# The whole last-node count moved between expert tiles 16 and 17, and the nodes' own scores moved ahead of the first scan

## The chip, the cores and the metric

The kernel runs on one core of one Trainium2 chip. The metric is the device time of one execution in microseconds (us), lower is better.

## The reference

The model is a small vision tower. 64 images of 96 x 96 become 64 tokens of 64 features each (a wavelet transform, a resize, a linear map), a class token is put in front, and four state-space layers run over the 65 tokens. That gives 64 x 65 = 4160 rows, which the last part takes as nodes of a graph:

```python
h = (x_flat @ W_gat).reshape(M, HEADS, NUM_EXPERTS)
src = jnp.concatenate([edge_index[0], loops])
dst = jnp.concatenate([edge_index[1], loops])
e = leaky_relu(a_src[src] + a_dst[dst], 0.2)
ee = exp(e - segment_max(e, dst)[dst])
alpha = ee / (segment_sum(ee, dst)[dst] + 1e-16)
agg = segment_sum(h[src] * alpha, dst) + b_gat
scores = _layernorm(agg, ln_gamma, ln_beta).reshape(M, HEADS, NUM_EXPERTS).mean(1)
topk_s, topk_i = top_k(scores, TOP_K); w = softmax(topk_s)
for ei in range(NUM_EXPERTS):              # 4 experts, 64 -> 128 -> 64
    g = jnp.where(topk_i == ei, w, 0.0).sum(-1)
    hh = gelu(x @ W1[ei] + b1[ei]); out = out + g[..., None] * (hh @ W2[ei] + b2[ei])
```

There are 262144 edges with random ends up to 16383, and indices past the last node are clamped to it. So most edges start at the last node, and for those only their number per destination matters: this is the **last-node count**. The other edges are few and are gathered one by one.

## The kernel before

Each engine runs its own list of instructions in order; semaphores join the lists. The first half (to about 300 us) makes the tokens and runs the layers. What follows is the part that the change touches. The page calls ScalarE ACT, VectorE DVE, TensorE PE, GpSimd POOL and SyncE's queue SPq.

**Expert tiles.** The four experts are applied to all nodes before anyone knows which are wanted: 4 x 9 = 36 tiles of up to 512 node rows, every ninth a short one of 128 (k = 8, 17, 26, 35). `expert_tile` (TensorE) multiplies tile k by `w1` (L637) and tile k-1 by `w2` (L646). `expert_act` (ScalarE) applies Gelu (L685) and copies the result of tile k-1 into one of four staging buffers (L670). `expert_store` (SyncE) writes it to the table `ye_tab` in HBM (L697, L701), one tile after the other. When all 36 are stored, SyncE loads the four tables back by node, 1056 KB each (L1745).

**The last-node count.** VectorE keeps the 528 wanted edge columns (`keep_last`, which ends with the codes of L1456). Each column is then spread into indicator rows and multiplied on TensorE into a table of counts. 240 columns are spread by ScalarE in three pieces (`count_steps_act`, L553, 66 instructions a piece; TensorE's part is L579, 80 products a piece). 288 are spread by VectorE in three pieces (`count_side_dve`: L534, L513, L515; TensorE's part is L565, 96 products a piece). VectorE has one buffer for this, so its piece i waits until TensorE has counted piece i-1. `steps_to_counts_act` and `steps_to_counts_pe` finish the table `hsum` (L587, L590, L600). SyncE stores it and loads it back by node as `lastc` (L1748, L1750).

**The graph.** GpSimd gathers the source rows of 192 edge columns per partition, the first 128 under one semaphore (L912). VectorE puts each destination's score to its edges (`chunk_dst`, L1567, 33 instructions), then scans: `scan_scores` (L1572 on) asks ScalarE for exponentials, and `scan_sums` (to L1602) ends with the scanned rows. SyncE stores them (L1755), and then GpSimd gathers the rows at which each node's edges end (L995), 17 columns for the upper part of the slots and 16 for the lower. `graph_start` (L1289 to L1316) makes each node's own score and that of the last node: it needs `lastc`, asks ScalarE for one Exp (L1843), and goes on when that is done. `add_bias` (L1320) needs the loaded expert tables. The second scan, of columns 128 to 191, follows. `chunk_merge` (L1612) with the upper rows, the gates and the weighted sum of the experts end in the first store of the result, and the same for the lower part in the last.

What sets the order is the text of the lists alone. Before the change VectorE's piece 1 of the count stands between the segment places and `chunk_dst`, and its piece 2 in the middle of `chunk_dst`; TensorE and ScalarE have all 36 tiles ahead of the first column of the count.

## Time and profile before

| | |
|---|---|
| median of 3 runs | 617.16 us (616.95 to 618.75) |
| the profiled execution | 613.87 us, its span 611.9 us |
| VectorE busy | 494.5 us, 81% |
| TensorE busy | 353.2 us, 58% |
| GpSimd busy | 359.3 us, 59% |
| ScalarE busy | 247.3 us, 40% |

The span runs from the first to the last instruction of the profiled execution; 1.97 us lie around it. The rows further down come from this one execution. Start times in them are from the start of the span.

### The profile page before, as it was taken

How to read it: one execution, taken by the hardware profiler on the slowest of the kernel's cores; microseconds unless marked ns; L12 is line 12 of the kernel's file. 1: busy time of each engine (PE TensorE's matmuls, PEld its weight loads, DVE VectorE, ACT ScalarE, POOL GpSimd, SP SyncE). 2: the span in 40 equal slices, each digit the busy share in tenths (PEclk: the TensorE clock that was granted, in tenths of full speed). 3: DMA queues.
4: the chain of work that ended last, by engine and by line, in shares of the span. 5: the costliest groups of instructions: out<-in, count | busy, mean ns of one | idle time of the engine just before them, and what ended most of it. 6: DMA issues, size and time to landing. Idle time of an engine off the chain costs nothing.

```text
span 611.9 us, 7984 instructions
## 1 busy us (share of the span) xinstructions
PE 353.2 (58%) x2188; PEld 269.7 (44%) x2188; DVE 494.5 (81%) x1577; ACT 247.3 (40%) x604; POOL 359.3 (59%) x551
## 2 busy tenths in 40 slices
PE   0668988755456656408789999999816640000000
PEld 0662358755455646408646555565716640000000
DVE  4997889699999999997778999900199998597886
ACT  0112011043585848457523222222699961001422
POOL 3070000699999999910047777777767777186710
PEclk9998555766859787858855555555658555555555
DMA  9500000020000000002053332333201119702110
GB/s 261 118 3 1 0 2 1 36 104 1 0 2 1 1 2 0 2 1 55 18 141 52 46 44 40 44 45 45 38 9 11 12 11 256 143 8 59 11 39 34
DMA packets 39146, 25.93 MB, mean 42 GB/s; under 512 B 33130, under 2 KB 37179, under 8 KB 37815
## 3 DMA queue, kind: packets, MB, share of 16 engines
q1 hardware_dynamic: 31047, 22.68, 13.6%
q0 software_dynamic: 6304, 2.43, 6.1%
q10 hardware_dynamic: 1744, 0.25, 0.3%
q8 instruction: 18, 0.29, 0.2%
q14 instruction: 33, 0.27, 0.2%
HBM read 13.99 MB, written 11.35 MB: 41 GB/s over the span
## 4 chain that ended last, share of the span: by engine, by line
PE 34%; DVE 33%; ACT 14%; DMA 6%; DVEq 5%; POOL 3%; issue 3%; SPq 0%; ACTq 0%; POOLq 0%
PE wide L637 11%; ACT spread_room L553 10%; PE wide L646 10%; DVE oh L1221 9%; PE wide L1940 4%; POOL key L995 3%; DMA last_tab<-hsum 3%; DVE xc L887 3%; DVE s L884 2%; DVE key L1070 2%; DVE u L897 2%; PE bank L751 2%; DVE s L891 1%; DVE key L1066 1%; ACT sq L709 1%
## 5 line engine op out<-in xcount | busy, mean ns | idle before, releaser
L912 POOL DMA_INDIRECT late<-node_tab,srci x164 | 157.5, 960 | 101.9 <-issue 101.9
L646 PEld LDWEIGHTS wide<-w,oh 128*128 128x128 f32 x264 | 58.8, 327 | 48.4 <-issue 46.0
L935 POOL TENSOR_SCALAR spread_room<-spread_room,key 128x128 f16<-128x128 f16 x160 | 77.6, 505 | 1.6 <-issue 1.6
L637 PE MATMUL wide<-uT,w 64*128 64x512 f32 (+1 forms) x72 | 67.4, 1067 | 1.2 <-DVEq L2059 1.2
L932 POOL TENSOR_SCALAR late<-spread_room,key 128x128 f16<-128x128 f16 x160 | 66.1, 433 | 2.0 <-issue 2.0
L646 PE MATMUL wide<-w,oh 128*128 128x64 f32 x264 | 65.5, 428 | 0.8 <-ACT oh L685 0.8
L718 PE MATMUL wide<-eye,u 128*128 128x128 f32 x112 | 24.2, 401 | 71.3 <-DVE u L897 63.7
L553 ACT ACTIVATE spread_room<-wlin,iota 128x160 bf16<-128x160 bf16 x198 | 63.2, 414 | 0.0
L1221 DVE SCALAR_TENSOR_TENSOR oh<-iota,late 128x128 f16<-128x128 f32 x160 | 58.3, 428 | 0.0
L718 PEld LDWEIGHTS wide<-eye,u 128*128 128x128 f32 x112 | 21.2, 213 | 73.4 <-DVE u L897 65.6
L685 ACT ACTIVATE oh<-wide,b1c 128x512 f32<-128x512 f32 (+1 forms) x36 | 23.3, 651 | 57.5 <-PE wide L637 57.5
L918 POOL TENSOR_SCALAR key<-tabs 128x160 f32<-128x160 f32 x1 | 0.3, 324 | 69.0 <-PE bank L763 69.0
L534 DVE COPY bank<-wlin 128x96 f32<-128x96 f32 x3 | 0.8, 261 | 43.8 <-PE bank L565 43.5
L1567 DVE COPY_PREDICATED late<-tabs,bank 128x768 f32<-128x768 uint16 x33 | 33.8, 1025 | 2.8 <-issue 0.5
L579 PE MATMUL bank<-spread_room 128*66 128x65 bf16 x240 | 15.8, 251 | 33.2 <-ACT spread_room L553 33.2
L1926 PE MATMUL wide<-waver,spread_room 96*96 96x32 f32 x128 | 20.7, 348 | 20.6 <-DMA pick<-c_pick 20.6
L513 DVE TENSOR_SCALAR spread_room<-bank 128x192 bf16<-128x192 bf16 x192 | 31.9, 245 | 0.2
L995 POOL DMA_INDIRECT key<-scan_tab,upperi x17 | 22.0, 1294 | 16.6 <-DMA scan_tab<-late 11.7
L579 PEld LDWEIGHTS bank<-spread_room 128*66 128x66 bf16 x240 | 15.4, 159 | 33.8 <-ACT spread_room L553 33.8
L1926 PEld LDWEIGHTS wide<-waver,spread_room 96*96 96x96 f32 x128 | 20.6, 280 | 20.6 <-DMA pick<-c_pick 20.6
L670 ACT ACTIVATE oh<-wide 128x256 f32<-128x256 f32 (+1 forms) x36 | 13.1, 365 | 40.3 <-PE wide L646 40.3
L611 ACT ACTIVATE key<-halves,key 128x193 f16<-128x193 f16 x80 | 28.6, 443 | 0.6 <-PE bank L789 0.6
(354 smaller groups left out, 942.9 us busy)
## 6 DMA issues: line engine op xcount, KB each, us to landing
spread_room<-ye_tab SPq DMA_DIRECT2D x4, 1056.0 KB, 11.8
ye_tab<-oh SPq DMA_DIRECT2D x64, 64.0 KB
late<-node_tab,srci POOLq DMA_INDIRECT x164, 3.0
spread_room<-in_x SPq DMA_DIRECT2D x4, 576.0 KB, 9.9
late<-in_edge_index SPq DMA_DIRECT2D x2, 1024.0 KB, 6.2
tab_save<-tabs SPq DMA_DIRECT2D x1, 2048.0 KB, 6.3
scan_tab<-late SPq DMA_DIRECT2D x1, 1536.0 KB, 6.6
h<-h_tab SPq DMA_DIRECT2D x1, 1056.0 KB
```

The lines of the kernel that those rows point to most:

```text
L513: v.tensor_scalar(hl[:, d], codes, d + 0.5, None, ALU.is_equal)
L553: m = act.activation(hl[:, d], codes, ACT.Sign, bias=iota[:, d:d + 1], scale=-1.0)
L637: pe.matmul(wide[:, (k % 2) * 512:(k % 2) * 512 + n], w1[lo:lo + 64, e, :], rhs, start=True, stop=True).then_inc(hid_mm, 1)
L646: last = pe.matmul(wide[:, (2 + b) * 512 + H * r4:(2 + b) * 512 + H * r4 + H], hidT[:, b, P * r4:P * r4 + P], w2[:, e, :], start=True, sto ...
L718: last = (pe.transpose(wide[:, 128 * i:128 * i + 128], u[:, 2 * i:2 * i + 2, :], eye[:, :]) if i < 16 else pe.transpose(wide[0:64, 2048:20 ...
L912: pool.indirect_dma_start(gath[:, l, :], None, node_tab, bass.IndirectOffsetOnAxis(ap=srci[:, l:l + 1], axis=0)).then_inc(signal, 16)
L932: pool.tensor_scalar(lo_rows_[:, j, :], hi_rows[:, j, :], klo[:, c + j:c + j + 1], 0.0, ALU.mult, ALU.add)
L935: pool.tensor_scalar(hi_rows[:, j, :], hi_rows[:, j, :], khi[:, c + j:c + j + 1], 0.0, ALU.mult, ALU.add)
L995: pool.indirect_dma_start(seg[:, k, :], None, table, bass.IndirectOffsetOnAxis(ap=index, axis=0))\
L1221: v.scalar_tensor_tensor(unused[:, j, :], iota[:, 0:P], cls[:, j:j + 1], base[:, :], ALU.is_equal, ALU.mult, accum_out=ranks[:, j:j + 1])
L1567: v.copy_predicated(adst[:, :, :], mid(place_m[:, s, :].bitcast(U16), HEADS), bc(node_dst[:, s, :], CW))
L1926: last = pe.matmul(wide[0:SIDE, (i % 4) * 512 + 32 * k:(i % 4) * 512 + 32 * k + 32], xs[:, 4 * i + k, :], waver[:, :], start=True, stop=True)
```

## The change

TensorE and ScalarE now do passes 0 to 16 of the tile loop (`FIRST_TILES = 17`), then all three pieces of the count with `steps_to_counts`, then passes 17 to 36. SyncE stores tiles 0 to 15, then waits for `hsum`, stores it and loads `lastc`, then goes on with tile 16. On VectorE piece 2 of the count comes after 11 instead of 16 of the 33 `chunk_dst` instructions, `graph_start` and `score_constants` come before the first scan, and `upper_dve` comes after it. ScalarE serves the one Exp of `graph_start` before those of the first scan. TensorE's two transposes for `upper_dve` come after the tiles. No arithmetic changes; `count_steps_act` gets bounds that are only ever called with the full range.

```diff
+        FIRST_TILES = 17
...
 @block.sync
-            for k in range(9 * EXPERTS):
+            for k in range(FIRST_TILES - 1):
+                expert_store(sp, k)
+
+            sp.wait_ge(hsum_ok, 1)
+            sp.dma_start(last_tab[0:NODES].rearrange("(a b) -> a b", b=DLO), hsum[:, :]).then_inc(hsum_st, 16)
+            sp.wait_ge(hsum_st, 32)
+            sp.dma_start(lastc[:, :], last_tab.rearrange("(p s) -> p s", s=SLOTS)).then_inc(hsum_in, 16)
+            for k in range(FIRST_TILES - 1, 9 * EXPERTS):
                 expert_store(sp, k)
...
-            sp.wait_ge(hsum_ok, 1)
-            sp.dma_start(last_tab[0:NODES].rearrange("(a b) -> a b", b=DLO), hsum[:, :]).then_inc(hsum_st, 16)
-            sp.wait_ge(hsum_st, 32)
-            sp.dma_start(lastc[:, :], last_tab.rearrange("(p s) -> p s", s=SLOTS)).then_inc(hsum_in, 16)
...
 @block.scalar
-            for k in range(9 * EXPERTS + 1):
+            for k in range(FIRST_TILES):
                 expert_act(act, k)
             for i in range(len(ACT_PIECES)):
-                count_steps_act(act, i)
+                count_steps_act(act, i, 0, THI)
             steps_to_counts_act(act)
+            for k in range(FIRST_TILES, 9 * EXPERTS + 1):
+                expert_act(act, k)
+
             act.wait_ge(a_req, 1)
+            act.activation(n4[:, 0:2], n4[:, 0:2], ACT.Exp).then_inc(a_done, 1)
+            act.wait_ge(a_req, 2)
             exp_edges(act, 0, LEAST_COLS)
-
-            act.wait_ge(a_req, 2)
-            act.activation(n4[:, 0:2], n4[:, 0:2], ACT.Exp).then_inc(a_done, 1)
...
 @block.tensor
-            for k in range(9 * EXPERTS + 1):
+            for k in range(FIRST_TILES):
                 expert_tile(pe, k)
-            for i in range(len(DVE_PIECES)):
+            for i in range(len(ACT_PIECES)):
                 count_side_pe(pe, i)
-                if i == 1:
-                    pe.wait_ge(upper_ok, 1)
-                    pe.transpose(bank6[0:1, 0:P], ecnt[:, 6:7], eye[:, :])
-                    pe.transpose(bank6[0:1, P:2 * P], kept[:, KEPT - 1:KEPT], eye[:, :]).then_inc(upper_mm, 1)
                 count_steps_pe(pe, i)
             steps_to_counts_pe(pe)
+            for k in range(FIRST_TILES, 9 * EXPERTS + 1):
+                expert_tile(pe, k)
+            pe.wait_ge(upper_ok, 1)
+            pe.transpose(bank6[0:1, 0:P], ecnt[:, 6:7], eye[:, :])
+            pe.transpose(bank6[0:1, P:2 * P], kept[:, KEPT - 1:KEPT], eye[:, :]).then_inc(upper_mm, 1)
...
 @block.vector
-            chunk_dst(v, 0, SLOTS // 2)
-            upper_dve(v)
+            chunk_dst(v, 0, SLOTS // 3)
             count_side_dve(v, 2)
-            chunk_dst(v, SLOTS // 2, SLOTS)
+            chunk_dst(v, SLOTS // 3, SLOTS)
+            graph_start(v, 16, 1)
+            score_constants(v)
             v.wait_ge(first_in, 16 * LEAST_COLS)
             scan_scores(v, 0, LEAST_COLS)
-            scan_sums(v, 0, LEAST_COLS, 1)
-            graph_start(v, 16, 2)
-            score_constants(v)
+            scan_sums(v, 0, LEAST_COLS, 2)
+            upper_dve(v)
             v.wait_ge(ye_in, 16 * EXPERTS)
```

ScalarE's list before, from the last tiles to the Exp of `graph_start` (`exponents_ready` is `a_req`; `u` holds the nodes' own scores, `late` and `tabs` the edges'):

```order
L596 ACTIVATE edge_sums<-bank 66x65 [waits last_steps_counted]
L598 ACTIVATE low_sums<-bank 65x65 [waits step_sums_differenced]
L600 ACTIVATE hsum<-bank 65x64 [waits step_sums_differenced]
L674 ACT_TABLE_LOAD
L674 ACTIVATE late<-late 128x4x128 [waits exponents_ready]
L675 ACTIVATE tabs<-tabs 128x4x128
L1843 ACTIVATE u<-u 128x264 [waits exponents_ready]
L674 ACTIVATE late<-late 128x4x64 [waits exponents_ready]
```

ScalarE's list after the change, the same stretch. The count's last instructions and the table load now have the 39 instructions of the remaining tiles between them, of which the first two and the last are shown:

```order
L598 ACTIVATE edge_sums<-bank 66x65 [waits last_steps_counted]
L600 ACTIVATE low_sums<-bank 65x65 [waits step_sums_differenced]
L602 ACTIVATE hsum<-bank 65x64 [waits step_sums_differenced]
L687 ACTIVATE oh<-wide,b1c 128x128 [waits expert_multiplied,hidden_multiplied]
L672 ACTIVATE oh<-wide 128x256 [waits expert_stored,expert_multiplied]
...
L672 ACTIVATE oh<-wide 128x64 [waits expert_stored,expert_multiplied]
L1847 ACT_TABLE_LOAD
L1847 ACTIVATE u<-u 128x264 [waits exponents_ready]
L676 ACTIVATE late<-late 128x4x128 [waits exponents_ready]
L677 ACTIVATE tabs<-tabs 128x4x128
L676 ACTIVATE late<-late 128x4x64 [waits exponents_ready]
```

The count moved ahead of 39 tile instructions, and the own-score Exp (L1843, now L1847) moved ahead of the edges' first; both Exps stand behind the last tile instruction, as before.

VectorE's list before, from the second part of `chunk_dst` through the first scan to `graph_start`:

```order
L1567 COPY_PREDICATED late<-tabs,bank 128x768 x17
L1572 TENSOR_TENSOR late<-late 128x4x128
...
L1602 SCALAR_TENSOR_TENSOR late<-late,tabs 128x128 x20
L1289 TENSOR_TENSOR u<-xc 128x132
...
L1307 TENSOR_SCALAR u<-u 128x132
L1310 TENSOR_TENSOR u<-u 128x132
...
L1636 TENSOR_REDUCE betar<-gamr 128x4
L1320 TENSOR_TENSOR spread_room<-spread_room,b2r 128x2112 x4
```

VectorE's list after the change, the same stretch:

```order
L1569 COPY_PREDICATED late<-tabs,bank 128x768 x22
L1291 TENSOR_TENSOR u<-xc 128x132
...
L1309 TENSOR_SCALAR u<-u 128x132
L1312 TENSOR_TENSOR u<-u 128x132
...
L1638 TENSOR_REDUCE betar<-gamr 128x4
L1574 TENSOR_TENSOR late<-late 128x4x128
...
L1604 SCALAR_TENSOR_TENSOR late<-late,tabs 128x128 x20
L1541 TENSOR_REDUCE junk<-bank 1x1
...
L1322 TENSOR_TENSOR spread_room<-spread_room,b2r 128x2112 x4
```

`graph_start`, with its wait for the own-score Exp between L1309 and L1312, moved from behind the first scan to the front of it, and `upper_dve` (L1541 on) moved behind the scan.

## Rows read from the trace of the kernel before

**Rows 1.** the page's first line

```profile
span 611.9 us, 7984 instructions
```

**Rows 2.** the chain that ended last: start us, us, what

```profile
435.83 63.20 ACT spread_room L553 x198
...
506.48 19.20 DMA last_tab<-hsum
526.07 6.55 DMA scan_tab<-late
...
559.30 3.94 DMA key<-scan_tab,upperi
```

**Rows 3.** timeline of ScalarE: start us, us, what

```profile
506.27 1.28 ACT L674 ACT_TABLE_LOAD   x1
```

**Rows 4.** timeline of VectorE, the codes

```profile
369.93 0.43 DVE L1456 TENSOR_SCALAR wlin<-sq 128x528 bf16<-128x528 f32 x1
```

**Rows 5.** timeline of VectorE, from the second spread on; the bracket is the idle time before

```profile
441.66 0.26 DVE L534 COPY bank<-wlin 128x96 f32<-128x96 f32 x1 [43.50 <-PE bank L565]
...
454.18 17.53 DVE L1567 COPY_PREDICATED late<-tabs,bank 128x768 f32<-128x768 uint16 x16
...
473.84 10.62 DVE L513 TENSOR_SCALAR spread_room<-bank 128x192 bf16<-128x192 bf16 x64
...
503.70 1.43 DVE L1572 TENSOR_TENSOR late<-late 128x512 f32<-128x512 f32 x1
...
529.14 0.30 DVE L1289 TENSOR_TENSOR u<-xc 128x132 f32<-128x132 f32 x1 [4.92 <-DMA u<-last_tab]
...
533.97 0.30 DVE L1310 TENSOR_TENSOR u<-u 128x132 f32<-128x132 f32 x1 [0.52 <-ACT u L1843]
...
537.24 9.16 DVE L1320 TENSOR_TENSOR spread_room<-spread_room,b2r 128x2112 f32<-128x2112 f32 x4
...
563.33 0.23 DVE L1612 TENSOR_TENSOR u<-key,u 128x68 f32<-128x68 f32 x1 [3.61 <-DMA key<-scan_tab,upperi]
...
585.63 0.23 DVE L1612 TENSOR_TENSOR u<-key,u 128x64 f32<-128x64 f32 x1
```

**Rows 6.** timeline of TensorE, start of tile 17

```profile
367.45 0.79 PE L637 MATMUL wide<-uT,w 64*128 64x128 f32 x2
```

**Rows 7.** timeline of TensorE, the end of the tiles and of the count

```profile
433.25 2.39 PE L646 MATMUL wide<-w,oh 128*128 128x64 f32 x10
435.44 6.19 PE L565 MATMUL bank<-spread_room 128*65 128x64 bf16 x96
...
499.07 5.28 PE L579 MATMUL bank<-spread_room 128*66 128x65 bf16 x80 [8.22 <-ACT spread_room L553]
...
505.52 0.48 PE L590 MATMUL bank<-step,low_sums 65*65 65x64 f32 x2 [0.31 <-ACT low_sums L598]
```

**Rows 8.** SyncE's queue: start us, us, what it issued

```profile
439.01 0.47 SPq L697 DMA_DIRECT2D ye_tab<-oh  x1
504.44 2.00 SPq L1745 DMA_DIRECT2D spread_room<-ye_tab  x4
```

**Rows 9.** what SyncE's queue waited for, 306 to 506 us: total, times, longest

```profile
SPq L695 <- DMA ye_tab<-oh: 66.1, 35, 5.8
...
SPq L701 <- ACT oh L670: 17.9, 21, 1.1
```

**Rows 10.** stretches: TensorE, its weights, VectorE, ScalarE, GpSimd busy, granted clock, DMA

```profile
306.70:435.64 128.94, 128.11 (x340) 76.50 (x341) 84.24 (x449) 36.06 (x71) 94.19 (x99) 0.50 0.34 57
279.64:283.30 3.66, 3.66 (x34) 3.55 (x32) 0.71 (x1) 3.57 (x11) 0.00 (x0) 1.00 0.00 0
469.00:471.00 2.00, 0.00 (x0) 0.00 (x0) 1.85 (x3) 2.00 (x8) 1.70 (x2) 0.93 0.15 12
```

**Rows 11.** GpSimd by line, 533 to 560 us: count, busy, mean ns, idle before

```profile
L995 POOL DMA_INDIRECT key<-scan_tab,upperi x17 | 22.0, 1294 | 16.6 <-DMA scan_tab<-late 11.7 <-issue 4.9
```

**Rows 12.** the same, 563 to 584 us

```profile
L995 POOL DMA_INDIRECT key<-scan_tab,endi x16 | 15.6, 972 | 7.8 <-issue 4.6 <-DMA scan_tab<-late 3.3
```

More of the change, by code:

```diff
@@ L537, in count_side_dve, with count_steps_act @@
             v.drain().then_inc(h_ok, 1)
-        def count_steps_act(act, i):
-            if i == 0:
+        def count_steps_act(act, i, lo, hi):
+            if i == 0 and lo == 0:
                 act.wait_ge(codes_ok, 1)
@@ L546, in count_steps_act @@
                 act.wait_ge(pads_st, 16 * (EXPERTS + 1))
-            if i >= 2:
+            if i >= 2 and lo == 0:
                 act.wait_ge(t_used, i - 1)
@@ L551, in count_steps_act @@
             hl = view.rearrange("p b (a v) j -> p v a b j", a=2)
-            for d in range(THI):
+            for d in range(lo, hi):
                 m = act.activation(hl[:, d], codes, ACT.Sign, bias=iota[:, d:d + 1], scale=-1.0)
-            m.then_inc(t_ok, 1)
+            if hi == THI:
+                m.then_inc(t_ok, 1)
         def clear_counts_pe(pe):
```

## The prediction, made before the changed kernel was run

> **What bounds the kernel now.** I read first the chain that ended last, then the timelines of the engines around it. Up to 300 us the change moves nothing, so the question begins at the expert tiles. The tiles hold TensorE until 435.6, then ScalarE spreads its 198 instructions of the count in one unbroken block of 63.2 us [rows 2, 7]. Its end, TensorE's last piece and the short exchange between the two give `hsum` at 506.25, where ScalarE's table load begins [rows 3]. From here the chain is a queue: SyncE issues the four loads of `ye_tab` at 504.4, the small store of `hsum` lands 19.2 us after its issue behind them, and only at 526.07 can SyncE issue the store of the first scan, which lands after 6.55 us [rows 2, 8]. GpSimd's 17 gathers follow, and VectorE merges at 563.33 [rows 5, 11]. The last 48.6 us are nearly all VectorE.
>
> VectorE itself idles in three places. It waits 43.5 us, up to 441.66, because TensorE counts its piece 0 only after the tiles; it waits 4.92 us for `lastc` and 3.61 us for the gathers [rows 5]. The first of these holes looks like the prize. But the first scan starts at 503.70 and its Exp needs ScalarE, which is free at 506.25. So VectorE and ScalarE arrive together, and a gain needs both earlier.
>
> **The change, up to the count.** Pass 17 of the tiles begins on TensorE at 367.45 [rows 6], so with the change TensorE stops there, and ScalarE some 0.5 us later. The codes are ready at 369.93 + 0.43 = 370.4 [rows 4]: a wait of 2.5 us. ScalarE's pieces end at 391.5, 412.5 and 433.6 (63.2 us in thirds).
>
> VectorE: its idle time of 43.50 us before 441.66 began at 398.16 [rows 5]. The wait goes, since TensorE has nothing else to do. Piece 1 takes 0.3 + 10.6 + 0.2 = 11.1 us (copy, 64 spreads, the rest) and ends at 409.4. Between 452.8 and 454.18 lie 1.4 us of preparation, then 11 of the `chunk_dst` instructions at 17.53/16 = 1.10 us: 422.9. Piece 2 ends at 434.1. The other 22 instructions take 24.1 us: VectorE is at `graph_start` at 458.2.
>
> TensorE alternates between VectorE's pieces (6.19 us) and ScalarE's (5.28 us) [rows 7]. Its last two start at 434.1, bound by VectorE's piece 2: 434.1 + 6.2 + 5.3 = 445.6. In the kernel before, the last ScalarE piece ended at 499.07 + 5.28 = 504.35, `hsum` came at 506.25 and TensorE's own last product at 506.0. So `hsum` is ready at 447.5 and TensorE returns to the tiles at 447.2. The two small DMAs take about 0.5 + 2 us and 529.14 - 525.68 = 3.5 us [rows 2, 5]; `lastc` is there at 453.5 and nobody waits for it.
>
> **The change, the tiles left.** In the kernel before, from 367.45 to the end of the last product at 433.25 + 2.39 = 435.64 are 68.2 us [rows 6, 7]. So TensorE ends at 515.4 and ScalarE's last copy at 515.6, against 506.25 for the end of its work before. Those 9.4 us are the 2.5 us for the codes, and the 445.6 - 433.6 = 12.0 us from ScalarE's last spread to TensorE's last count, where it was 5.3 us.
>
> **The new wait.** VectorE stands in `graph_start` at 458.2, works 4.3 us up to its request (529.14 to 533.45, since the wait of 0.52 us ends at 533.97 [rows 5]), and then waits. The Exp it asks for is behind 20 tiles on ScalarE. In VectorE's queue behind this wait are the first scan, `upper_dve`, `add_bias`, the second scan and everything after. ScalarE reaches it at 515.6, loads the table (1.28 us [rows 3]), takes about 0.5 us: 517.4. The idle time of VectorE is then about 55 us, more than the 43.5 us removed. After it come 533.97 to 537.24 = 3.3 us of `graph_start` and constants, so the first scan starts at 520.7 instead of 503.70. It takes 20.5 us as before (503.70 to 529.14 - 4.92 = 524.2; its own wait for Exp is in this). It ends at 541.2.
>
> **From the scan to the end.** The store of `hsum` no longer stands in front of the first scan's store, which can be issued at 541.2: +15.1 us against 526.07. The ye loads: the last tile's store was issued 439.01 - 435.64 = 3.4 us after TensorE's end, plus 0.5 us and about 1.9 us to land (66.1/35 [rows 9]), so they start at 521.2. Before, they and the small store needed from 504.44 to 525.68, 21.2 us: until 542.4. This ties with the scan's end and I add nothing for it. The store lands 6.55 us later and the gathers start 0.7 us after that as before, at 548.5.
>
> The 17 gathers took 22.0 + 4.9 = 26.9 us [rows 11]; the 16 later ones 15.6 + 4.6 = 20.2 us, or 1.26 each [rows 12]. At that rate 17 take 21.4 us; the other 5.5 us fell together with `add_bias` (537.24, 9.16 us [rows 5]). Now `upper_dve` (about 1.6 us, the 2.1 us between 471.71 and 473.84 less the copy) comes first, `add_bias` runs from 542.8 to 552.0, and only 3.5 us of it lie under gathers. I keep 2.1 of the 5.5 us and give back 3.4.
>
> Sum: +15.1 - 3.4 = **+11.7 us** at `chunk_merge` (563.33 becomes 575.0). The second scan ends at about 552.0 + 13.3 (546.4 to 559.7) = 565.3, so the gathers end last, as before. The lower gathers no longer wait for a store; they start right behind the upper and end 20.2 us later, with the landing at about 595, before VectorE needs them (575.0 + 22.3 = 597.3 [rows 5]). So the tail is unchanged. The profiled execution took 613.87 us, 1.97 around its span of 611.9 [rows 1]; with the change 625.6. The median of the runs lies 3.3 us above it, so I forecast 617.16 + 11.7 = **628.9 us**.
>
> **TensorE's clock.** Through the tiles the granted clock was 0.50, 1.2 GHz, though TensorE was busy 128.11 of 128.94 us [rows 10]. In the layers, 34 products of 128 columns ran at 1.00 in 3.66 us [rows 10], 0.11 us each, where the tiles' L646 takes 2.39/10 = 0.24 [rows 7]. The clock was 0.93 just behind one of the count's bursts [rows 10], so the remaining tiles may begin at the full clock. What they do at 1.2 GHz for 128 us says they lose it again, so I take 68.2 us; the bound is 6.5 us less (below).
>
> The Trainium skill (TensorE: Matmul & The Clock Gate, Why this matters for your kernels) says that TensorE kept busy without gaps gets the full clock. By that rule the remaining tiles would stay at 2.4 GHz and this would be the first rival below; the row of the tiles speaks against it.
>
> **The rivals.** *The tiles stay at the full clock.* For it: they now follow a dense burst. Against it: the 128 us at 0.50. TensorE's half of a tile would fall from 3.4 us, but SyncE's stores set a floor: it waited 17.9 us for ScalarE [rows 9], so 36 stores alone need (128.9 - 17.9)/36 = 3.08 us each, and 20 tiles 61.7 instead of 68.2. That is 6.5 us less: +5.2, 622.4 us. Chance 0.08.
>
> *The gathers stay slow, or the scan's store queues.* If the 5.5 us belong to the gathers of this place and not to `add_bias`, or if the ye loads end 3 us later than the scan and hold its store, the result is 3 to 3.5 us later: 632.3 us. Chance 0.13.
>
> *VectorE's own chain decides.* If the gathers' time were hidden altogether, VectorE would come to `chunk_merge` at 565.3 instead of 563.33: +2.0, 619.2 us. Nothing in the rows shows gathers that quick; this is the floor while the tiles take 68.2 us. Chance 0.03.
>
> *The other side: the tiles turn out so quick that nothing is lost.* With full clock and quicker stores, the own-score Exp would have to come 11.7 us earlier, at 505.7; 20 tiles in 56.5 us, 2.8 us each. From there on it is a gain; at 2.5 us each it would be -6, 611 us. The stores' floor of 3.08 speaks against it. Chance 0.03.
>
> That the change does not do what it says (VectorE held until the tiles are over) is excluded by the lists: the Exp stands behind the last tile on ScalarE. What is left open is by how much.
>
> **How the numbers follow.** The forecast has 0.73; its own range is 626.5 to 631.5, from 1 to 2 us for a tile or two at the full clock, and 2 us either way in the gathers. The range to 8 in 10 takes in part of the slow rival and stops short of the first: 624.0 to 633.0 us. A measurement of this kernel can tell 0.3%, 1.9 us, from no change; +2.0 is at that border. Faster 0.02, within 0.3% 0.03, slower 0.95.
>
> **What would show it.** In the profile of the changed kernel: no wait of 43.5 us in front of the second spread; `hsum` near 447; on VectorE one wait of 50 to 56 us for the Exp of `graph_start` (L1312), ended by ScalarE near 517; the clock at 0.50 through the second tiles, which take 68 us; the first scan's store near 541; 17 gathers of about 23.5 us; no idle time in front of the lower part's merge. The forecast fails if the tiles' clock stays at 1.00, if the ye loads end well after 542, or if the gathers stay at 27 us.

## The result: slower, by less than half of the forecast

The changed kernel takes 622.55 us (median of 4, 622.34 to 623.15), the kernel before 617.52 us beside it (4 runs, 616.95 to 618.75): a ratio of 1.008, 95% interval 1.0063 to 1.0098, or 5.0 us slower. Forecast were 628.9 us with a range of 624 to 633: the side was right, the size was not. A later comparison on another chip, below, gave 7.4 us: 623.48 against 616.07.

The first line of the page, against [rows 1]:

```profile
span 620.8 us, 7984 instructions
```

The end of the chain, against [rows 2] (start us, us, what). ScalarE's 63 us block and the 19.20 us of `last_tab<-hsum` have left it. TensorE's last tile is there now, and the first scan behind it:

```profile
435.09 6.19 PE bank L567 x96
...
512.86 2.34 PE wide L648 x10
...
541.07 5.07 DMA scan_tab<-late
...
569.80 2.26 DMA key<-scan_tab,upperi
```

VectorE's timeline, against [rows 5] (the bracket is the idle time before). No row waits 43.5 us for the second spread. One row waits 53.27 us for ScalarE, whose Exp (L1847) is behind all its tile work:

```profile
399.29 0.26 DVE L535 COPY bank<-wlin 128x96 f32<-128x96 f32 x1
...
459.23 0.29 DVE L1291 TENSOR_TENSOR u<-xc 128x132 f32<-128x132 f32 x1
...
517.21 0.30 DVE L1312 TENSOR_TENSOR u<-u 128x132 f32<-128x132 f32 x1 [53.27 <-ACT u L1847]
...
520.48 1.43 DVE L1574 TENSOR_TENSOR late<-late 128x512 f32<-128x512 f32 x1
...
542.85 9.16 DVE L1322 TENSOR_TENSOR spread_room<-spread_room,b2r 128x2112 f32<-128x2112 f32 x4
...
572.15 0.23 DVE L1614 TENSOR_TENSOR u<-key,u 128x68 f32<-128x68 f32 x1 [6.76 <-DMA key<-scan_tab,upperi]
...
594.49 0.22 DVE L1614 TENSOR_TENSOR u<-key,u 128x64 f32<-128x64 f32 x1
```

ScalarE and TensorE, against [rows 3, 4, 6, 7]. ScalarE waits 2.52 us for the codes and has its 198 spreads behind it at 434.7. `hsum` is there at 447.88, 58 us sooner than before. The tiles are over at 515.18, though, where ScalarE ended its part at 506.25:

```profile
371.48 63.21 ACT L554 ACTIVATE spread_room<-wlin,iota 128x160 bf16<-128x160 bf16 x198 [2.52 <-DVEq L1459]
...
447.66 0.22 ACT L602 ACTIVATE hsum<-bank 65x64 f32<-65x64 f32 x1 [0.42 <-PE bank L592]
...
515.46 1.28 ACT L1847 ACT_TABLE_LOAD   x1
```

```profile
447.55 0.48 PE L639 MATMUL wide<-uT,w 64*128 64x128 f32 x2
...
512.79 2.39 PE L648 MATMUL wide<-w,oh 128*128 128x64 f32 x10
```

SyncE's queue, against [rows 8]. The small store of `hsum` no longer has anything large in front; its next row, which waits for it, follows 1.55 us later. The last tile's store is issued only 11.7 us after TensorE's end, not 3.4:

```profile
447.90 0.33 SPq L1743 DMA_DIRECT2D last_tab<-hsum  x1
449.45 0.33 SPq L1745 DMA_DIRECT2D u<-last_tab  x1
...
526.88 0.47 SPq L699 DMA_DIRECT2D ye_tab<-oh  x1
528.62 2.08 SPq L1754 DMA_DIRECT2D spread_room<-ye_tab  x4
541.07 0.32 SPq L1759 DMA_DIRECT2D scan_tab<-late  x1
565.45 0.32 SPq L1761 DMA_DIRECT2D scan_tab<-late  x1
```

And the stretch of the 20 tiles, against [rows 10] (the stretch, then its length and what each engine was busy in it, TensorE, its weights, VectorE, ScalarE, GpSimd; then the granted clock), with its first 2.2 us apart. The clock is 0.72 over those and 0.50 right after, that is 1.2 GHz, with TensorE busy for the whole 67.91 us:

```profile
447.29:515.20 67.91, 67.91 (x184) 41.01 (x184) 14.94 (x24) 19.15 (x39) 48.96 (x53) 0.51 0.36 40
447.29:449.50 2.21, 2.21 (x12) 2.01 (x12) 2.06 (x3) 0.59 (x2) 1.60 (x3) 0.72 0.18 26
449.50:452.00 2.50, 2.50 (x5) 0.89 (x4) 2.35 (x3) 0.67 (x2) 1.89 (x3) 0.50 0.33 46
```

What differs beside the last tile stores shows in the DMA queue of GpSimd's gathers of source rows (the queue, its packets, MB, the share of the 16 DMA engines' time that they took). First the kernel before, 415 to 440 us, beside its last tiles, then the changed kernel, 500 to 527 us:

```profile
q0 software_dynamic: 640, 0.25, 10.9%
```

```profile
q0 software_dynamic: 582, 0.22, 52.4%
```

GpSimd issues a gather every 1.25 us in both stretches. But its last gathers hold the DMA engines more than five times as long for each packet, and the change has put the last tiles beside them, which is the likely reason for the 11.7 us. From 485 to 500 us the share is 19.2% in the kernel before, with no tile store there, and 20.3% in the changed kernel. So the late gathers are slow in both kernels; why stays open.

GpSimd's gathers of scanned rows, against [rows 11, 12]: the lower part's no longer wait for a store.

```profile
L997 POOL DMA_INDIRECT key<-scan_tab,upperi x17 | 19.0, 1116 | 30.6 <-DMA scan_tab<-late 25.7 <-issue 4.9
L997 POOL DMA_INDIRECT key<-scan_tab,endi x16 | 15.5, 969 | 4.9 <-issue 4.9
```

### The profile page after: what moved, and what is told of

It reads as the page before. It is cut to its first block, busy times and chain, and to the rows that moved or that the text cites. A ratio compares the mean times of both kernels' runs of the same rounds, so it can differ in the third digit from the quotient of the medians.

```text
span 620.8 us, 7984 instructions
## 1 busy us (share of the span) xinstructions
PE 356.0 (57%) x2188; PEld 273.1 (44%) x2188; DVE 495.0 (80%) x1577; ACT 247.4 (40%) x604; POOL 354.8 (57%) x551
## 4 chain that ended last, share of the span: by engine, by line
DVE 52%; PE 25%; DVEq 8%; ACT 4%; issue 4%; POOL 3%; DMA 2%; ACTq 0%; SPq 0%; POOLq 0%
DVE oh L1223 9%; PE wide L639 5%; PE wide L648 5%; DVE spread_room L514 5%; PE wide L1946 4%; POOL key L997 3%; DVE lastkey L1435 3%; DVE xc L889 2%; DVE s L886 2%; DVE key L1072 2%; DVE u L899 2%; DVE conv L1431 2%; DVE late L1569 2%; PE bank L753 2%; DVE tabs L1507 1%
## 5 line engine op out<-in xcount | busy, mean ns | idle before, releaser
L914 POOL DMA_INDIRECT late<-node_tab,srci x164 | 155.9, 950 | 103.8 <-issue 103.8
L720 PE MATMUL wide<-eye,u 128*128 128x128 f32 x112 | 25.5, 419 | 69.2 <-DVE u L899 62.7
L720 PEld LDWEIGHTS wide<-eye,u 128*128 128x128 f32 x112 | 22.5, 223 | 70.9 <-DVE u L899 64.3
L1312 DVE TENSOR_TENSOR u<-u 128x132 f32<-128x132 f32 x1 | 0.3, 297 | 53.3 <-ACT u L1847 53.3
L567 PE MATMUL bank<-spread_room 128*65 128x64 bf16 x288 | 18.6, 246 | 40.2 <-DVEq L538 40.2
L997 POOL DMA_INDIRECT key<-scan_tab,upperi x17 | 19.0, 1116 | 30.6 <-DMA scan_tab<-late 25.7
L567 PEld LDWEIGHTS bank<-spread_room 128*65 128x65 bf16 x288 | 18.2, 159 | 40.6 <-DVEq L538 40.6
L1932 PE MATMUL wide<-waver,spread_room 96*96 96x32 f32 x128 | 20.7, 347 | 20.9 <-DMA pick<-c_pick 20.9
```

Source lines behind the costliest of these rows:

```text
L720: last = (pe.transpose(wide[:, 128 * i:128 * i + 128], u[:, 2 * i:2 * i + 2, :], eye[:, :]) if i < 16 else pe.transpose(wide[0:64, 2048:20 ...
L914: pool.indirect_dma_start(gath[:, l, :], None, node_tab, bass.IndirectOffsetOnAxis(ap=srci[:, l:l + 1], axis=0)).then_inc(signal, 16)
L997: pool.indirect_dma_start(seg[:, k, :], None, table, bass.IndirectOffsetOnAxis(ap=index, axis=0))\
L1932: last = pe.matmul(wide[0:SIDE, (i % 4) * 512 + 32 * k:(i % 4) * 512 + 32 * k + 32], xs[:, 4 * i + k, :], waver[:, :], start=True, stop=True)
```

## The experiments

Four questions were open. Is the part of the loss that the forecast had and the runs had not to be looked for in the kernel before or in the changed one? Is it the tiles' place or VectorE's order that costs? Does the wait for ScalarE cost what it lasts? And are the gathers slow because of `add_bias`?

### Both kernels once more

The kernel before, untouched.

> The kernel before, unchanged, for a second profiled execution. The first one took 613.87 us where the timed runs take 617.5, and the changed kernel's profile (622.63) lies on its own timed runs. Theory A: the small store of hsum, which waits behind the four ye loads, lands 22 to 23 us after its issue in an ordinary execution instead of 19.2, so the first scan's store goes out 3 us later; the change takes this store out of the way. Theory B: the 3.5 us lie in the first 300 us, which both kernels share. The start of TensorE's first expert tile (306.76 in the first profile, 307.8 in the changed kernel) tells: A leaves it near 307, B moves it to 309 or later.

Measured: 616.72 us (10 runs), ratio 1.0001 (0.9974 to 1.0029). Its profile took 616.7 us, 2.8 more than the one the prediction was built on. VectorE's timeline and the chain of this profile show where this execution loses them:

```profile
531.49 0.30 DVE L1289 TENSOR_TENSOR u<-xc 128x132 f32<-128x132 f32 x1 [6.51 <-DMA u<-last_tab]
...
562.74 0.23 DVE L1612 TENSOR_TENSOR u<-key,u 128x68 f32<-128x68 f32 x1 [0.65 <-DMA key<-scan_tab,upperi]
...
588.56 0.23 DVE L1612 TENSOR_TENSOR u<-key,u 128x64 f32<-128x64 f32 x1 [3.71 <-DMA key<-scan_tab,endi]
```

```profile
507.71 21.43 DMA last_tab<-hsum
...
562.14 3.25 DMA scan_tab<-late
...
585.97 2.56 DMA key<-scan_tab,endi
```

The upper merge is even 0.6 us sooner than at 563.33 in [rows 5]. But `lastc` came later, so did everything on VectorE, the store of the second scan is issued at 562.14 and not at 559.78, the lower gathers wait for it, and the lower merge waits 3.71 us for them: 588.56, where [rows 5] have 585.63 and no wait. Of the 2.4 us by which that store is later, 1.6 are the longer wait for `lastc` (6.51 us, not 4.92), and 0.8 arose ahead of the tiles, which begin at 307.58 instead of 306.76. So theory A had the store of `hsum` right, but the time goes by way of the second scan and not of the first, and theory B had little of it. In the first profile this wait was absent by a hair: its last lower gather was issued at 582.57, which with the 2.56 us of this chain makes 585.1, and its rows were read at 585.63.

The changed kernel, untouched.

> The changed kernel once more, untouched. Theory (the kernel before scatters because its small hsum store and its first scan's store queue behind the four ye loads; the changed kernel has neither queue in front of the upper part): 622.0 to 623.5 us again, its executions within 1.5 us of each other where the kernel before spreads over 4 us and more, and again a ratio of 1.007 to 1.011. Rival (the spread belongs to the chip and not to the kernel): its executions spread as widely as those of the kernel before, 4 us or more.

Measured: 623.48 us (621.61 to 623.77), before 616.07 (615.66 to 617.04), ratio 1.0119. The median is within 1 us of the first, though the ratio is a little above the range expected. That the kernel before scatters more was not borne out on this chip: its 7 runs lie within 1.4 us, those of the changed kernel within 2.2. On the chip of the comparison before, 26 runs of the kernel before had spread over 6 us. The profiled execution of the changed kernel was this time the fastest of its four, 1.9 us below the median.

### The queue in the kernel before

```diff
-            for e in range(EXPERTS):
-                sp.dma_start(ye[:, e], ye_rows[:, e]).then_inc(ye_in, 16)
-
             sp.wait_ge(hsum_ok, 1)
...
             sp.dma_start(lastc[:, :], last_tab.rearrange("(p s) -> p s", s=SLOTS)).then_inc(hsum_in, 16)
+            for e in range(EXPERTS):
+                sp.dma_start(ye[:, e], ye_rows[:, e]).then_inc(ye_in, 16)
```

> The kernel before with one change: SyncE stores hsum and loads lastc ahead of the four ye loads, so the small store has no large load in front of it. Theory (in the kernel before the queue of the hsum store behind the ye loads sets the first scan's store, and its varying length makes the executions scatter): hsum store issued near 506.5, landed 2 to 3 us later, lastc on VectorE near 513 and no wait of 4.9 to 6.5 us there; the first scan's store is issued at the scan's end, 524 to 525 instead of 526 to 529.5, but stands behind the ye loads now, which start 5 us later (510 to 531), so the gathers begin near 533 as before, within 2 us; 613 to 617 us, spread under 3 us. Rival (VectorE's own chain is what sets the kernel before): no more than 1 us less and the same spread.

Measured: 612.32 us (611.49 to 612.97), ratio 0.9935 (0.9919 to 0.9952), 3.75 us faster and a little under the range expected. SyncE's queue and VectorE's merges:

```profile
507.55 0.33 SPq L1745 DMA_DIRECT2D last_tab<-hsum  x1
509.27 0.33 SPq L1747 DMA_DIRECT2D u<-last_tab  x1
...
525.43 0.32 SPq L1754 DMA_DIRECT2D scan_tab<-late  x1
556.27 0.32 SPq L1756 DMA_DIRECT2D scan_tab<-late  x1
```

```profile
561.83 0.30 DVE L1612 TENSOR_TENSOR u<-key,u 128x68 f32<-128x68 f32 x1 [5.61 <-DMA key<-scan_tab,upperi]
...
584.23 0.23 DVE L1612 TENSOR_TENSOR u<-key,u 128x64 f32<-128x64 f32 x1
```

The store of `hsum` takes 1.7 us instead of 19 to 21, VectorE has no wait for `lastc`, and the second scan's store goes out 5.9 us sooner than in the repeat above. The wait of the lower merge is gone. Of the 4.3 us between this profile and the repeat above, 3.4 lie behind the upper merge and 0.9 ahead of it. The scan's own store gained nothing: it takes 9.48 us from 525.43, as it runs beside the ye loads now. So the queue in front of the `hsum` store delays `lastc`, the second scan and, by that, the lower merge.

### The order of VectorE alone

```diff
-        FIRST_TILES = 17
+        FIRST_TILES = 37
```

> The changed kernel with all 37 expert passes ahead of the count again, so only the second half of the change is left: the own scores in front of the first scan, upper_dve and TensorE's transposes behind it, 11 and 22 destination spreads around the third count piece, and hsum stored ahead of the ye loads. Theory (the change loses by what stands in front of the first scan on VectorE): hsum near 506.5 to 508, graph_start begins near 511 with lastc, scan store issued at 538 to 540, upper merge 569 to 571, 620 to 622.5 us, nearly as slow as the whole change. Rival (dividing the tiles is what costs): 612 to 616 us, the time of the kernel before or of the one with hsum stored first.

Measured: 623.0 us (621.57 to 624.29), before 615.95, ratio 1.0116 (1.0086 to 1.0146). VectorE's timeline, and a row of the chain:

```profile
443.18 0.26 DVE L535 COPY bank<-wlin 128x96 f32<-128x96 f32 x1 [43.48 <-PE bank L567]
...
513.41 0.30 DVE L1291 TENSOR_TENSOR u<-xc 128x132 f32<-128x132 f32 x1 [8.33 <-DMA u<-last_tab]
...
573.63 0.30 DVE L1614 TENSOR_TENSOR u<-key,u 128x68 f32<-128x68 f32 x1 [7.03 <-DMA key<-scan_tab,upperi]
```

```profile
542.35 5.06 DMA scan_tab<-late
```

No tile was moved against the kernel before, and yet this kernel costs what the whole change costs, a little over the 620 to 622.5 us expected. VectorE waits 8.33 us for `lastc` with the first scan behind it, and the scan's store is issued at 542.35. In this order of VectorE, moving the tiles exchanges a wait of 43.5 us and one of 8.3 for one of 53.3, and buys nothing. So the division of the tiles isn't needed for the loss. Whether it would cost by itself is another question, which the next kernel answers.

### Undoing the order, and serving the Exp early

The first scan in front of `graph_start` again, and ScalarE's two Exps in that order again, the tiles divided as in the change:

```diff
             act.wait_ge(a_req, 1)
+            exp_edges(act, 0, LEAST_COLS)
+            act.wait_ge(a_req, 2)
             act.activation(n4[:, 0:2], n4[:, 0:2], ACT.Exp).then_inc(a_done, 1)
-            act.wait_ge(a_req, 2)
-            exp_edges(act, 0, LEAST_COLS)
...
-            graph_start(v, 16, 1)
-            score_constants(v)
             v.wait_ge(first_in, 16 * LEAST_COLS)
             scan_scores(v, 0, LEAST_COLS)
-            scan_sums(v, 0, LEAST_COLS, 2)
+            scan_sums(v, 0, LEAST_COLS, 1)
+            graph_start(v, 16, 2)
+            score_constants(v)
             upper_dve(v)
```

> The changed kernel with graph_start and score_constants back behind the first scan (and ScalarE's two Exps back in that order); the count stays between the tiles. Theory: VectorE does scan_scores before it waits, so after ScalarE's last tile only the sums remain, and the first scan ends near 531 instead of 541. Queue free: its store lands by 537, the gathers run under add_bias at their slow rate, chunk_merge near 567 instead of 572: about 617 us. Rival, the store queues behind the expert tables' loads (issued near 529): it lands near 543, chunk_merge near 569.5: about 620 us.

Measured: 621.11 us (8 runs), before 616.19, ratio 1.0081 (1.0054 to 1.0107): the rival's 620, not 617. VectorE waits 35.56 us for the edges' Exp here. The old order with the tiles divided costs 4.9 us, the new order with the tiles undivided 7.1: either half of the change brings nearly the whole loss by itself, as the whole costs 5.0 and 7.4.

Next, the own scores' Exp between two passes of the tiles on ScalarE, in the changed kernel:

```diff
             for k in range(FIRST_TILES, 9 * EXPERTS + 1):
+                if k == 22:
+                    act.wait_ge(a_req, 1)
+                    act.activation(n4[:, 0:2], n4[:, 0:2], ACT.Exp).then_inc(a_done, 1)
                 expert_act(act, k)
 
-            act.wait_ge(a_req, 1)
-            act.activation(n4[:, 0:2], n4[:, 0:2], ACT.Exp).then_inc(a_done, 1)
             act.wait_ge(a_req, 2)
```

> The changed kernel, but ScalarE serves the own-score Exp ahead of its tile pass 22 instead of behind the last tile (two more table loads). Theory: VectorE's wait of 53 us in graph_start goes, but the first scan's Exp is still behind the tiles, so VectorE now waits there: the scan ends near 532.5 instead of 541. Queue free: 614 to 615 us. Rival, the store queues behind the expert tables' loads: about 620 us. If the own-score Exp were not what VectorE waits for, nothing would change: 622.5 us.

Measured: 620.39 us (7 runs), ratio 1.007 (1.0039 to 1.0102), again the rival's 620. The wait of 53 us is 2.76 us now, and VectorE waits 32.04 us for the edges' Exp instead. And this with the first scan's Exps too, at pass 28, so that neither Exp stands behind the tiles (the lines that served them behind the tiles are gone, which is not shown here):

```diff
+                if k == 28:
+                    act.wait_ge(a_req, 2)
+                    exp_edges(act, 0, LEAST_COLS)
                 expert_act(act, k)
```

> The changed kernel with both Exps served between tiles of ScalarE: the own scores' ahead of pass 22, the first scan's ahead of pass 28. The change's cost is a wait for ScalarE, so both waits should go: VectorE enters the first scan near 480 (the gathered rows come then) and ends it near 500. But SyncE still issues the ye loads first, near 526, and the scan's store stands behind them: first upper gather near 543, upper merge 567 to 570, 618 to 621 us. If instead the wait for the Exp were all that costs (no queue), the gathers would begin at 527 at the latest, the merge would come at 553 to 560, and the time be 603 to 610 us.

Measured: 623.11 us (622.62 to 623.34), ratio 1.0109 (1.0092 to 1.0126). The wait of 53 us for the Exp is gone, and not one microsecond has been gained. In its profile VectorE ends the first scan at 500.9, 30 us before SyncE comes to the store. VectorE then waits in other places: 14.80 us for TensorE's transposes, which the change had put behind the last tile, and 26.07 us for the ye loads. The first of the two, then SyncE's queue and the store in the chain:

```profile
515.71 0.28 DVE L1541 TENSOR_REDUCE junk<-bank 1x1 f32<-1x128 f32 x1 [14.80 <-PE bank L1998]
```

```profile
529.43 2.06 SPq L1754 DMA_DIRECT2D spread_room<-ye_tab  x4
531.53 0.44 SPq L1759 DMA_DIRECT2D scan_tab<-late  x1
```

```profile
531.53 15.48 DMA scan_tab<-late
```

The scan's store stands behind all tile stores and the four ye loads. Issued at 531.53, it takes 15.48 us and lands at 547.0; in the changed kernel it was issued at 541.07, took 5.07, and landed at 546.1. `scan_first` and `own_exp_at_22` show the same at 530.52 + 12.35 = 542.9 and 531.33 + 12.74 = 544.1. This was more than expected of `both_exp` (618 to 621), but the no-queue case, 603 to 610, is plainly out.

### The third piece earlier

```diff
-            chunk_dst(v, 0, SLOTS // 3)
             count_side_dve(v, 2)
-            chunk_dst(v, SLOTS // 3, SLOTS)
+            chunk_dst(v, 0, SLOTS)
```

> The changed kernel with VectorE's last count piece ahead of all 33 chunk_dst instructions instead of behind 11. Theory (ScalarE's work is the path to the Exp that VectorE waits for): TensorE's last count ends with ScalarE's last piece, hsum comes at 442 instead of 448, the tiles, the Exp and everything behind come 6 us earlier: about 616.5 us. Rival (the loads of the expert tables hold the first scan's store): the store is issued 6 us earlier but lands behind the loads, and less than half of it is gained: 619 to 621 us.

Measured: 616.97 us (10 runs), ratio 1.0007 (0.9986 to 1.0028), level with the kernel before. TensorE's last two count pieces waited for VectorE's third in the change (13.46 us before 435.09); with it done first, the store of `hsum` is issued at 440.81, the own scores' Exp is there 6.5 us sooner (510.69), the ye loads are issued at 517.35 and the scan's store at 534.54, landing after 7.50 us. The median is the theory's, not the rival's. From profile to profile (618.33 against 622.63) the gain is only 4.3 us, as 2.4 of the 6.5 are lost in the slower store. So the 12.0 us from ScalarE's last spread to TensorE's last count, a term of the prediction, were real, and about half of them avoidable.

### Store first, bias last

`both_exp` with the first scan's store ahead of tile 32's on SyncE, and `add_bias` behind the second scan on VectorE:

```diff
             for k in range(FIRST_TILES - 1, 9 * EXPERTS):
+                if k == 32:
+                    sp.wait_ge(scan_ok, 1)
+                    sp.dma_start(first_rows, scans[:, 0:LEAST_COLS, :]).then_inc(first_st, 16)
                 expert_store(sp, k)
...
-            sp.wait_ge(scan_ok, 1)
-            sp.dma_start(first_rows, scans[:, 0:LEAST_COLS, :]).then_inc(first_st, 16)
...
-            v.wait_ge(ye_in, 16 * EXPERTS)
-            for e in range(EXPERTS):
-                add_bias(v, e)
...
             scan_sums(v, LEAST_COLS, CW, 3)
+            v.wait_ge(ye_in, 16 * EXPERTS)
+            for e in range(EXPERTS):
+                add_bias(v, e)
```

> As both_exp, and SyncE stores the first scan ahead of expert tile 32's store, thus before the ye loads, and VectorE adds the ye bias behind the second scan. Theory (what costs in the changed kernel is the order Exp, store, loads, and nothing of the tiles themselves): scan store issued near 501, upper gathers begin as soon as GpSimd's earlier gathers are over, 522 to 528, second scan ends near 540, add_bias near 555, upper merge 550 to 557, 602 to 609 us, faster than both kernels. Rival (the gathers of the second scan's rows, or the tiles' stores, then set the end): merge not before 563, 614 us or more.

Measured: 610.93 us (609.5 to 611.53), ratio 0.9906 (0.989 to 0.9923): 12.5 us under the changed kernel. The upper gathers are out of the chain and the ye loads last, issued at 538.04; three of the last tile stores in the chain take 9.19, 9.77 and 6.33 us beside the scan's store and the slow gathers. The expected 602 to 609 left this out. Two things changed against `both_exp`, the place of the store and that of `add_bias`. `bias_late` below shows that the second alone gains nothing in the changed kernel; what it adds to the first was not run. With the third count piece first as well:

> full_overlap with the third count piece ahead of all destination spreads, which gave 6 us in piece2_first. hsum near 441, the tiles end near 508.5 and their last store near 530 instead of 536, ye there near 546 instead of 552; then GpSimd's earlier gathers (second scan at 535) and VectorE's own work set the end: upper merge 557 to 559, 606.5 to 609.5 us. If the tiles' end is not what holds the ye loads, it stays at 610 to 611.

Measured: 607.42 us (606.06 to 609.15), ratio 0.9868 (0.9835 to 0.9901). This beats both kernels, the one before by 8.5 us. `before_hsum_first`, with its tiles undivided, has 3.75 of these by a single moved store. VectorE's timeline:

```profile
532.70 0.86 DVE L1574 TENSOR_TENSOR late<-late 128x256 f32<-128x256 f32 x1 [13.82 <-DMA late<-node_tab,srci]
...
548.68 9.16 DVE L1322 TENSOR_TENSOR spread_room<-spread_room,b2r 128x2112 f32<-128x2112 f32 x4 [2.37 <-DMA spread_room<-ye_tab]
557.76 0.22 DVE L1614 TENSOR_TENSOR u<-key,u 128x68 f32<-128x68 f32 x1
```

Of the waits for an Exp 0.52 and 2.96 us are left. VectorE waits 14.81 us, up to 517.27, for TensorE's transposes behind the last tile, then 13.82 us for the rows of the second scan, and 2.37 us for ye. The first of the three holds up the second scan by nothing, as its rows come only at 532.70. From there on it works with hardly a wait. The last variant issues the scan's store behind the last tile's store, still ahead of the ye loads:

> full_piece2 with the first scan's store issued behind the last tile's store and still ahead of the ye loads. Theory (the 1.5 MB store and the upper gathers that it frees hold up the last tile stores, 9 us each in full_overlap where 4 to 6 are usual): the last tile store at 520 to 523, scan store then, landed within 5 to 7 us, ye there at 540 to 545, upper merge 556 to 559, 606 to 609 us, the same as full_piece2 or up to 1 us less. Rival (an early store is worth more than it costs the tiles): 1 to 4 us slower than full_piece2, the upper gathers being last.

Measured: 611.22 us (610.24 to 612.68), ratio 0.9933 (0.991 to 0.9955), 3.8 us behind `full_piece2`: the rival holds. The tile stores do end sooner without the scan's store among them, the last issued at 523.63 instead of 533.58. But the scan's store takes 8.70 us, the upper gathers start only at 533.59, and they are last again (5.97 us of waiting at the merge).

### The slow gathers

The changed kernel with `add_bias` behind the second scan, no other edit:

> The changed kernel with VectorE's four ye bias additions (9.16 us) moved behind the second scan. Theory (a gather of GpSimd takes 1.96 instead of 0.94 us while these long additions run): the first upper gathers, at 546 to 551, take 0.95 to 1.15 us, and the slow ones move with the additions to about 556 to 565; the sum of the 17 stays 18 to 20 us, and the time within 1.5 us of the changed kernel, 621.5 to 624.5 us. Rival (the first gathers of a row are slow because they come behind the scan's store): the slow ones stay at 546 to 553.

Measured: 623.7 us (623.55 to 624.47), before 615.95, ratio 1.0138 (1.0113 to 1.0163). GpSimd's gathers (start us, us) and the additions of VectorE:

```profile
546.39 0.94 POOL L997 DMA_INDIRECT key<-scan_tab,upperi  x1 [24.15 <-DMA scan_tab<-late]
...
559.41 0.94 POOL L997 DMA_INDIRECT key<-scan_tab,upperi  x1 [0.30 <-issue]
560.66 1.95 POOL L997 DMA_INDIRECT key<-scan_tab,upperi  x1 [0.30 <-issue]
562.91 1.97 POOL L997 DMA_INDIRECT key<-scan_tab,upperi  x1 [0.30 <-issue]
...
569.72 0.94 POOL L997 DMA_INDIRECT key<-scan_tab,upperi  x1 [0.31 <-issue]
```

```profile
559.42 9.18 DVE L1322 TENSOR_TENSOR spread_room<-spread_room,b2r 128x2112 f32<-128x2112 f32 x4
```

The time is in the range expected. The first gathers take 0.94 us now; the four of 1.95 to 1.97 us moved to where the four additions are. The 17 take 20.7 us together (19.0 in the changed kernel), a little over the 18 to 20 expected, since all four additions lie under them now. One such gather starts every 2.27 us, the length of one addition, instead of every 1.25. The Trainium skill (SBUF — State Buffer, Who interferes with whom) says that a VectorE instruction with two inputs in SBUF contends with a GpSimd instruction that reads SBUF; this trace agrees, with 1.96 us against 0.94.

## Why the forecast missed

**Right.** The wait for the own scores' Exp took the place of the one removed: 53.27 us, forecast 55, ended by ScalarE at 517.2 (517.4). `hsum` was stored at 447.90 (447.5), and the scan's store was issued at 541.07 (541.2). The tiles took 67.91 us (68.2), at 1.2 GHz but for the first 2.2, so the rival of the full clock fell; that its 622.4 us are next to the 622.55 measured is chance. The 17 gathers needed 23.9 us from 546.89 to 570.74 (23.5). The tail from the upper to the lower merge was 22.34 us (22.3).

**Right by luck.** The ye loads were over when the scan's store went out, as forecast, but by two errors that cancelled. They were issued 7.4 us later than forecast (528.62, not 521.2), because the 3.4 us from TensorE's end to the last tile's store, read beside earlier and quicker gathers, became 11.7. And they needed less time: they were there by 542.85, where `add_bias` reads them, so within 14.2 us instead of 21.2. In the kernel before they ran beside the last gathers, until 521.7; in the changed kernel these were over at 521.2, ahead of the loads. That this made them quicker is likely and was not tested.

**Mis-sized, 2.9 us.** The upper merge was forecast at 575.0 and came at 572.15. The first scan's store landed after 5.07 us, not the 6.55 of [rows 2]: 1.5 us. The last gather landed after 2.26 us, not 3.94 [rows 2]: 1.7 us. In the first profile it was in flight together with the second scan's store, issued at 559.78, which is the likely reason: in the changed kernel that store is 4 us older, in the repeat of the kernel before it is issued 1.9 us behind the last gather, and the rows are read within 2.5 us. The gathers took 0.35 us more. With it the profile was forecast at 625.6 us and is 622.63.

**Failed, 3.7 us.** This is the step "The median of the runs lies 3.3 us above it, so I forecast 617.16 + 11.7". It took the distance between the first profile and the median as a constant of both kernels. But the changed kernel's profile, 622.63, is at its median of 622.55, and in the kernel before most of the distance comes from a wait of 3.71 us at the lower merge. This wait is present in the second profile, which is at its median (616.7, 616.72), and absent in the first. What lies between the upper merge and the end of the profiled run shows it:

- kernel before, first profile: 613.87 - 563.33 = 50.54
- kernel before, second profile: 616.7 - 562.74 = 53.96
- changed kernel: 622.63 - 572.15 = 50.48; again: 621.61 - 571.09 = 50.52
- `before_hsum_first`: 612.39 - 561.83 = 50.56; `full_piece2`: 608.27 - 557.76 = 50.51

The changed kernel's lower gathers follow the upper ones without a wait, and in neither of its profiles does it pay those 3.4 us. It gives back as much of its loss. Together: 11.7 - 2.9 = 8.8 us between the first profiles, less 3.7 (the 617.52 of the comparison less 613.87, with 0.1 for the other kernel's own distance): about 5.0. Of the 3.7 the second profile accounts for 2.8, that is 3.4 behind the upper merge less 0.6 ahead of it; the rest is not placed. How often an execution goes without the wait is not known from two profiles, and an offset of this size can have other causes too: the changed kernel's own repeat was 1.9 us below its median with no such wait.

**The reason given.** The prediction's sum leads the loss through the 55 us wait, to the scan's end and the issue of its store. `both_exp` has none of this wait and is as slow, `reorder_alone` has all tiles in front and is as slow. What the slow kernels share is the moment at which the first scan's store has landed, and the upper merge follows it by 26 to 27 us:

- changed kernel: 541.07 + 5.07 = 546.1, merge 572.15
- `reorder_alone`: 542.35 + 5.06 = 547.4, merge 573.63
- `both_exp`: 531.53 + 15.48 = 547.0, merge 572.87
- `own_exp_at_22`: 531.33 + 12.74 = 544.1, merge 569.91
- `scan_first`: 530.52 + 12.35 = 542.9, merge 569.89
- `piece2_first`: 534.54 + 7.50 = 542.0, merge 567.88
- `before_hsum_first`, for comparison: 525.43 + 9.48 = 534.9, merge 561.83

In the kernel before itself the store landed at 526.07 + 6.55 = 532.6 and the merge followed after 30.7 us, as four additions of `add_bias` and the slower last landing fell into it.

The wait fixes when the store is issued, and SyncE's order of the ye loads fixes when it lands as well, at nearly the same time. Either alone suffices, so neither alone can be priced by taking it away.

## What to carry to other kernels

Look at the margins in a profile and not only at the waits: a merge that starts half a microsecond after its last gather has landed can be a wait in the next execution, and then an edit that moves what lies ahead of it need not cost what the first profile says. When a profile lies below the timed runs beside it, its distance to the median must be explained before it is carried over to another kernel. When a long wait is removed, ask what the freed result stands behind in the next queue. Here the first scan ended 40 us sooner, and its store stood behind the tile stores and 4.2 MB of loads and landed no sooner; the kernels that store it ahead of the loads are the ones that gained from the divided tiles.

## What the runs showed of the hardware

- A store of 16 KB issued behind four loads of 1 MB took 19.2 and 21.4 us from issue to landing. With nothing large in front of it in its queue the next row followed after 1.55 and 1.7 us.
- The store of 1.5 MB took 5.06 to 5.08 us when the loads were over, 12.35 to 15.48 us close behind the same loads.
- Additions of 128x2112 floats on VectorE slow an indirect gather on GpSimd from 0.94 to 1.96 us, one gather for each addition.
- Indirect gathers of as many packets took 10.9% of the DMA engines' time in one stretch and 52.4% in a later one. Beside the later ones the last 64 KB tile stores of `both_exp` took 6.04 and 6.12 us to land.
- TensorE, busy in every one of 67.91 us with products in fp32, was granted 0.50 of its clock all but the first 2.2 us.
